# A mixture-of-experts down product: the second token tile's weighted sum moved from VectorE to ScalarE and GpSimd

## What was changed

For each pair `m`, VectorE sums only the first (even) token tile. ScalarE reads the second tile from PSUM after VectorE's sum of the first, scales it by the token's weight and writes it to a new SBUF tile `share` of two buffers. GpSimd adds that to `acc`. Both new steps come in their engine's order after the first chunk of pair `m + 5`; those of the last four pairs follow the last chunk. TensorE's next down product into the bank waits for VectorE's sum and ScalarE's scaling, and the store of a half waits for VectorE's and GpSimd's sums.

```diff
+        share = sb("share", [P, 2, D])
...
             for b in range(B):
-                sp.wait_ge(acc_ready, 2 * (b + 1))
+                sp.wait_ge(dn_used, NE * (b + 1))
+                sp.wait_ge(added, NE * (b + 1))
...
             nc.gpsimd.tensor_tensor(gu3[:, n % 2, :], g1[:, n % 2, :], u3[:, n % 2, :], ALU.mult).then_inc(gu3_ready, 1)
+            if n % NC == 0 and n // NC > AHEAD:
+                add_share(pool, n // NC - AHEAD - 1)
+
+        def add_share(pool, m):
+
+            b, e = m // NE, m % NE
+            odd = 2 * b + 1
+            pool.wait_ge(share_ready, m + 1)
+            if e == 0:
+                pool.wait_ge(m7_read, use["bias", b] + 1)
+            else:
+                pool.wait_ge(added, m)
+            nc.gpsimd.tensor_tensor(acc[:, odd, :], share[:, m % 2, :], acc[:, odd, :], ALU.add).then_inc(added, 1)
...
             for n in range(Y2_CHUNK, NX * NC):
                 gate_times_up(pool, n)
+            for m in range(NX - AHEAD - 1, NX):
+                add_share(pool, m)
...
                 nc.scalar.activation(th[:, n % 2, :], g1[:, n % 2, :], ACT.Tanh, scale=0.5 * 1.702).then_inc(th_ready, 1)
+                if n % NC == 0 and n // NC > AHEAD:
+                    weigh_share(n // NC - AHEAD - 1)
+
+            def weigh_share(m):
+
+                b, e = m // NE, m % NE
+                act.wait_ge(dn_used, m + 1)
+                if m >= 2:
+                    act.wait_ge(added, m - 1)
+                nc.scalar.activation(share[:, m % 2, :], ps[:, 4 + m % 2, D:2 * D], ACT.Copy,
+                                     scale=cwh[:, 2 * b + 1, e:e + 1]).then_inc(share_ready, 1)
...
                 expert_half(n)
+            for m in range(NX - AHEAD - 1, NX):
+                weigh_share(m)
...
                 else:
-                    dve.wait_ge(dn_used, 2 * (m - b))
-                for t in tiles_of(b):
-                    nc.vector.scalar_tensor_tensor(acc[:, t, :], ps[:, 4 + m % 2, (t % 2) * D:(t % 2 + 1) * D], cwh[:, t, e:e + 1], acc[:, t, :],
-                                                   ALU.mult, ALU.add).then_inc(acc_ready if e == NE - 1 else dn_used, 1)
+                    dve.wait_ge(dn_used, m)
+                even = 2 * b
+                nc.vector.scalar_tensor_tensor(acc[:, even, :], ps[:, 4 + m % 2, 0:D], cwh[:, even, e:e + 1], acc[:, even, :],
+                                               ALU.mult, ALU.add).then_inc(dn_used, 1)
...
-                    if (m - 2) % NE == NE - 1:
-                        pe.wait_ge(acc_ready, 2 * ((m - 2) // NE + 1))
-                    else:
-                        pe.wait_ge(dn_used, 2 * (m - 1 - (m - 2) // NE))
+                    pe.wait_ge(dn_used, m - 1)
+                    pe.wait_ge(share_ready, m - 1)
```

More of the change, by code:

```diff
@@ L200, in build @@
         lg_ready, ex_ready, cw_ready = sem("lg_ready"), sem("ex_ready"), sem("cw_ready")
-        acc_ready = sem("acc_ready")
+        share_ready, added = sem("share_ready"), sem("added")
         g_ps, u_ps, g1_ready, u1_ready = sem("g_ps"), sem("u_ps"), sem("g1_ready"), sem("u1_ready")
```

## The program it belongs to

```python
flat = hidden_states.reshape(B * S, H)
scores = jax.nn.softmax(flat @ router_weight.T + router_bias, axis=-1)
topk_w, topk_idx = jax.lax.top_k(scores, TOP_K)              # TOP_K = 2
gu = jnp.einsum('th,ehn->ten', flat, gate_up_proj) + gate_up_bias
gate = jnp.minimum(gu[..., :I], LIMIT)                       # I = 256, LIMIT = 7
up = jnp.clip(gu[..., I:], -LIMIT, LIMIT)
act = (up + 1.0) * gate * jax.nn.sigmoid(gate * ALPHA)
down = jnp.einsum('tei,eih->teh', act, down_proj) + down_bias
gathered = jnp.take_along_axis(down, topk_idx[:, :, None], axis=1)
out = (gathered * topk_w[:, :, None]).sum(axis=1)
x = x + out
```

## Where the time went without the edit

| | |
|---|---|
| three runs | 167.39, 169.95, 174.75 us; median 169.95 us |
| profiled execution | 167.26 us, span 165.5 us, granted clock 0.979 |
| TensorE busy | 139.6 us, 84% |
| VectorE busy | 130.4 us, 79% |
| ScalarE busy | 90.4 us, 55% |
| GpSimd busy | 49.6 us, 30% |

### One profiled run, no edit

The page is one execution under the profiler, slowest core; times in us unless marked ns, Lnnn a source line. Parts: engine busy times, 40 slices in busy tenths (PEclk is TensorE's granted clock), DMA queues, the critical chain, the costliest instruction groups (busy, mean ns, idle before and its releaser), DMA issues.

```text
span 165.5 us, 3124 instructions
## 1 busy us (share of the span) xinstructions
PE 139.6 (84%) x1040; PEld 84.2 (51%) x1043; DVE 130.4 (79%) x331; ACT 90.4 (55%) x241; POOL 49.6 (30%) x93
## 2 busy tenths in 40 slices
PE   7967946888957577999999989589999999599972
PEld 2443414764424321344444444245577799479962
DVE  4665986425899798999999975936668999999982
ACT  3040883430992024889888867558644465256620
POOL 8460057001000212112210412323334555255530
PEclk9999997599999999999999999999999999999999
DMA  5999000389661000223000000000000000001001
GB/s 161 357 376 307 3 0 4 39 182 174 128 102 17 0 4 0 33 45 60 8 4 6 4 6 0 10 0 0 0 4 0 0 0 0 2 6 32 0 0 32
DMA packets 7087, 8.71 MB, mean 53 GB/s; under 512 B 664, under 2 KB 4000, under 8 KB 7072
## 3 DMA queue, kind: packets, MB, share of 16 engines
q1 hardware_dynamic: 6784, 7.70, 19.4%
q10 hardware_dynamic: 288, 0.82, 1.4%
HBM read 4.98 MB, written 0.26 MB: 32 GB/s over the span
## 4 chain that ended last, share of the span: by engine, by line
PE 41%; DVE 30%; issue 11%; ACT 8%; POOL 5%; DMA 3%; SPq 0%; DVEq 0%; POOLq 0%; ACTq 0%
PE ps L1000 8%; PE ps L988 5%; PE ps L1015 5%; DVE big L729 4%; PE ps L1018 4%; DVE m L748 4%; PE ps L1034 4%; ACT big L394 4%; DMA w<-pack 3%; PE ps L971 3%; DVE xbo L740 3%; DVE big L710 3%; PE ps L862 3%; ACT big L469 2%; DVE xn L526 2%
## 5 line engine op out<-in xcount | busy, mean ns | idle before, releaser
L748 DVE TENSOR_REDUCE m<-ps 128x2 f32<-128x1024 f32 x32 | 38.6, 1218 | 1.1 <-PE ps L971 0.4
L445 ACT ACTIVATE pT<-ps 128x512 f32<-128x512 f32 x64 | 34.6, 591 | 6.3 <-PE ps L988 5.7
L310 POOL TENSOR_TENSOR big<-big 128x256 f32<-128x256 f32 x32 | 25.0, 782 | 32.5 <-DVE big L713 32.5
L469 ACT ACTIVATE big<-ps,bup 128x256 f32<-128x256 f32 x32 | 15.0, 470 | 13.7 <-PE ps L1018 13.5
L1015 PE MATMUL ps<-xnT,wexp 128*128 128x256 f32 x64 | 20.2, 397 | 1.7 <-DVE big L710 1.7
L1000 PE MATMUL ps<-pT,vaug 128*32 128x256 f32 x256 | 20.4, 391 | 0.0
L710 DVE TENSOR_SCALAR big<-ps,w 128x256 f32<-128x256 f32 x32 | 15.2, 476 | 5.6 <-PE ps L1015 5.4
L988 PE MATMUL ps<-qst,kst 64*128 64x256 bf16 x128 | 19.5, 273 | 0.1
L1018 PE MATMUL ps<-xnT,wexp 128*128 128x256 f32 x64 | 19.0, 379 | 0.0
L473 ACT ACTIVATE big<-big 128x256 f32<-128x256 f32 x32 | 13.2, 413 | 9.9 <-DVE big L710 9.5
L1034 PE MATMUL ps<-wexp,big 128*128 128x128 f32 x128 | 17.1, 278 | 1.2 <-DVE xbo L740 1.2
(11 more groups left out here) (134 smaller groups left out, 199.1 us busy)
## 6 DMA issues: line engine op xcount, KB each, us to landing
wexp<-gu SPq DMA_DIRECT2D x1, 2048.0 KB, 11.6
kst<-kparts SPq DMA_DIRECT2D x8, 256.0 KB, 5.5
qst<-qparts SPq DMA_DIRECT2D x16, 64.0 KB, 2.4
ctx_sb<-ctxT ACTq DMA_DIRECT2D x1, 512.0 KB, 3.7
w<-pack SPq DMA_DIRECT2D x1, 453.5 KB, 5.8
w<-pack ACTq DMA_DIRECT2D x1, 284.0 KB, 5.1
msk<-maskc SPq DMA_DIRECT2D x1, 280.0 KB, 6.0
xs<-x SPq DMA_DIRECT2D x1, 256.0 KB, 4.4
```

The lines of the kernel that those rows point to most:

```text
L310: nc.gpsimd.tensor_tensor(gu3[:, n % 2, :], g1[:, n % 2, :], u3[:, n % 2, :], ALU.mult).then_inc(gu3_ready, 1)
L445: nc.scalar.activation(pT2[:, g % RING, s::2, :], psb(4 + s).rearrange("p (j q) -> p j q", j=2), ACT.Exp, scale=float(HD2) ** -0.5).then_i ...
L748: nc.vector.tensor_reduce(m2[:, qt, 2 * pair:2 * pair + 2], ps[:, s2_bank(g):s2_bank(g) + 2, :], AX.X, ALU.max).then_inc(m2_ready, 1)
```

## Timing with the edit

Run time went up by 2.9%.

The change made the kernel slower: 173.34 us median (172.54 to 174.06, 4 runs) against 169.79 us (167.39 to 174.75, 4 runs), ratio 1.0286 with a 95% interval of 1.0143 to 1.0428. The ratio leaves out the two slow executions of the kernel before, 169.95 and 174.75 us, and so is not 173.34 / 169.79. The interval lies above 1 but doesn't decide whether the loss is more than 2%. The time is above the predicted range of 167.3 to 172.6 us. The profiled execution has a span of 170.8 us, before 165.5 us. Both kernels issue their first down product at the same time (118.83 us before, 118.89 us after), so the 5 us arise behind it.

A forecast was written before the change was run, and what follows sets the result against it. TensorE was taken to set the pace and VectorE its two stalls; -0.6 us (first stall) + 0.6 us (end) = 0 on a median of 169.95 us gave 170.0 us, range 167.3 to 172.6 us.

The forecast's parts named there:

- TensorE sets the pace with 2.62 us an expert: Feed-forward part from 125 us on: TensorE takes 2.62 us between down products, and the change doesn't shorten that.
- TensorE's first stall: TensorE's 1.7 us wait for VectorE's gate while VectorE ranks the second half's experts; claimed to shrink by 0.6 us.
- the relief of VectorE: One of two sums per expert leaves VectorE, 0.3 us an expert; it reaches the ranking earlier, put at 0.6 us.
- The second stall: TensorE's 1.2 us wait for an earlier down product's sum before the last down products; claimed to stay.
- The end: Last pair's sums before the store: 0.61 us before, about 1.25 us with the change, 0.6 us more.
- The strongest way to the other side: Weighting and addition stretch each expert's loop by 0.3 us, ten times; with the end 173.6 us; slower by over 2%: 0.12.

## Review

### Why the prediction was wrong

The main cause: the second half of the down product's PSUM bank is now freed by ScalarE, and ScalarE comes to it only after the up product and the tanh of a chunk that TensorE has just computed. With two banks TensorE must wait for that before its next down product, and the loop of one expert, from one down product to the next, grew from 2.62 to 3.21 us. It is shown by the kernel with the change's work and order untouched and a third bank: its loop is 2.62 us, and it takes 0.9957 of the time before (0.9921 to 0.9994), where the change takes 1.0286 (1.0143 to 1.0428).

- **That TensorE sets the pace with 2.62 us an expert, and that the change leaves this as it is: this is the step that failed.** The period before was read rightly, but the new wait was looked at only for the end, not for every turn, and so the loop got no term in the sum. Up to the last three down products the longer loop cost 4.37 us of the 5.17 us by which the stretch from the first down product to the last sum grew. In every turn this wait closes a ring: down product, gate and up product (2.01 us from the start of the down product), ScalarE's reading of the up product, tanh and weighting (1.04 us with their overlaps), and the hand-overs, 3.21 us in all. That ScalarE had idle time (55% busy) says nothing about where in its order the idle time lies. The wait alone, added to the kernel before with no work, brought the loop to 2.91 us, the ring without the weighting.
- **TensorE's first stall, 1.7 us during the ranking of the experts, was to shrink by 0.6 us; it grew to 3.0 us.** The weighting stands behind a tanh that needs VectorE's gate, and the gate stands behind the ranking; so the bank was held for the whole ranking. With a third bank the wait was 1.5 us, 0.2 us less than before and a third of what was put down for the relief of VectorE.
- **The second stall, 1.2 us ahead of the last down products, stayed, at 1.0 us, as forecast.** It is the wait for the first of the five weightings that follow the last chunk.
- **The end, 0.6 us longer: right.** From the last down product's end to the last addition's it was 168.44 - 167.11 = 1.33 us, before 163.21 - 162.55 = 0.66 us. In a kernel with the change in another order and the last four pairs summed by VectorE alone it was 0.65 us.
- **The strongest way to the other side, a loop 0.3 us longer for the added work, 173.6 us, came near the measured 173.34 us, but for another reason.** The added work alone, with both sums left on VectorE, made a ratio of 1.0118, and lengthened the stretch from the first down product to the last sum by 1.90 us, against 5.17 us with the change. Where VectorE is relieved of a sum, the work doesn't lengthen the loop: with the third bank it is TensorE's own 2.62 us with all that work in it. That its time came near is luck, as the wait that lengthened the loop wasn't in its price.
- The repair that the trace suggests at once, the weighting ahead of the up product where ScalarE stood still for 1.23 us, doesn't work: ratio 1.0255. ScalarE then waits for VectorE's sum and VectorE for ScalarE's up product, and that ring takes 3.01 us, with a third bank as well (ratio 1.0194).

How much of the 4.37 us in the loop is the wait and how much the work can't be divided exactly, as both overlap. The third bank takes the whole of it away and the work stays, so the work doesn't cost these 4.37 us without the wait.

### What to carry to other kernels

When an operation that frees a buffer moves to another engine, write down what stands ahead of it in that engine's order and follow the ring round: the buffer's writer, what the new engine does first, the release, the writer again. If the way round takes longer than the turns of the writer that the buffers leave for it (here one turn of 2.62 us with two banks, and the way took 3.21 us), idle time on the new engine doesn't help. One buffer more, which leaves one turn more, did here. Moving the operation forward helps only if it doesn't start to wait for the engine that it relieves. Price the wait at every turn of the loop and not only at the end.

### What the runs showed of the hardware

- VectorE's last operation of a chunk, with two SBUF operands, took 0.42 us before and 0.68 us where GpSimd's addition ran. In the change the addition ran from 159.11 to 159.61 us, and the operation that began at 159.22 us ended at 159.90, 0.29 us after it. The Trainium skill ("SBUF — State Buffer", "Who interferes with whom") says that a VectorE instruction with two SBUF inputs contends with a GpSimd instruction that reads SBUF, and that the later one is blocked until the first ends; the end of the operation in this trace agrees with it. With the third bank the loop is 2.62 us although the operation takes 0.68 us there too. With the work alone such an operation took 0.62 us; how much of that kernel's 1.90 us this makes wasn't separated.
- Two stalls of TensorE of almost the same length were followed by different clocks. After 3.10 us, in the kernel with the wait alone, the granted clock was 0.50 (1.2 of 2.4 GHz) from 146 to 152 us; after 2.99 us, with the change, it was 1.00 there. A stall can cost more than its length: in the first case the next turn took 2.5 us more.
